# Two-layer attention and expert kernel: the order of VectorE's work at the first score tiles, and which expert weights are split

**Profiler page.** One profiled execution on the slowest core, in us unless ns is written; L12 is line 12 of the kernel. 1 busy time (PEld: TensorE's weight loads), 2 busy tenths in 40 slices (PEclk: granted clock), 3 DMA queues, 4 the chain that ended last, 5 costly groups with the idle time before them and its releaser, 6 DMA issues.

```text
span 517.8 us, 10414 instructions; the slowest of 8 cores (511.8 to 517.8 us)
## 1 busy us (share of the span) xinstructions
PE 486.8 (94%) x3517; PEld 442.1 (85%) x3517; DVE 392.8 (76%) x974; ACT 335.9 (65%) x816; POOL 258.6 (50%) x289
## 2 busy tenths in 40 slices
PE   4886999999999999999999999999999999899995
PEld 4775988989989989898889899999999999677774
DVE  5896778568588697798887843788999997687452
ACT  3874687586598686887876644667867664145463
POOL 2325255165275494585544000977876885324441
PEclk9997999999999999999999999999999999999999
DMA  6661100200300600300001410899798840000000
GB/s 174 177 179 60 42 2 3 79 23 1 103 3 1 224 2 4 100 1 1 1 3 41 163 42 3 311 281 300 262 289 239 277 146 14 2 1 0 2 2 17
DMA packets 24599, 46.25 MB, mean 89 GB/s; under 512 B 3666, under 2 KB 17388, under 8 KB 24548
## 3 DMA queue, kind: packets, MB, share of 16 engines
q1 hardware_dynamic: 24548, 45.59, 28.3%
HBM read 45.37 MB, written 0.22 MB: 88 GB/s over the span
## 4 chain that ended last, share of the span: by engine, by line
PE 73%; DVE 11%; issue 4%; ACT 3%; DMA 3%; POOL 2%; SPq 2%; DVEq 1%; ACTq 0%; POOLq 0%
PE g_banks L66 8%; PE g_banks L68 7%; PE g_banks L67 7%; PE l_psP L676 5%; PE l_psO L66 5%; PE l_psO L68 4%; PE l_psO L67 4%; PE l_psJ L66 3%; PE l_psJ L67 3%; PE l_psJ L68 3%; PE e_psY L66 2%; PE l_psJ L1479 2%; PE e_psY L68 2%; PE e_psY L67 2%; PE l_psJ L717 2%
## 5 line engine op out<-in xcount | busy, mean ns | idle before, releaser
L2195 POOL TENSOR_TENSOR e_gl<-e_gf,e_gh 128x212 fp32r<-128x212 f32 x56 | 50.8, 910 | 50.6 <-ACT e_gh L2023 50.3
L879 ACT ACTIVATE l_pr<-l_pr,l_nm 120x964 f32<-120x964 f32 (+4 forms) x56 | 56.0, 999 | 20.2 <-DVE l_nm L1060 20.1
L1060 DVE CUSTOM_DVE_ANT_0 l_pr<-g_banks,g_mask 120x964 f32<-120x964 f32 (+3 forms) x48 | 55.3, 1152 | 13.5 <-PE g_banks L68 13.4
L887 ACT ACTIVATE l_pth<-l_psP 128x480 fp32r<-128x480 f32 (+2 forms) x78 | 39.8, 545 | 29.3 <-PE l_psP L676 29.3
L66 PE MATMUL l_psO<-l_pth,l_vh 128*128 128x240 f32 (+1 forms) x192 | 56.6, 295 | 1.0 <-DVE l_ptl L1066 0.8
L66 PE MATMUL g_banks<-e_xth,e_uhi 128*128 128x212 f32 x200 | 54.9, 275 | 0.6 <-POOL e_ulo L2201 0.6
L67 PE MATMUL g_banks<-e_xtl,e_uhi 128*128 128x212 f32 x200 | 54.8, 274 | 0.0
L68 PE MATMUL g_banks<-e_xth,e_ulo 128*128 128x212 f32 x200 | 54.7, 274 | 0.0
L67 PE MATMUL l_psO<-l_ptl,l_vh 128*128 128x240 f32 (+1 forms) x192 | 53.1, 276 | 0.0
L68 PE MATMUL l_psO<-l_pth,l_vl 128*128 128x240 f32 (+1 forms) x192 | 53.1, 276 | 0.0
L66 PE MATMUL g_banks<-l_kh,l_qh 128*120 128x512 f32 (+4 forms) x104 | 42.7, 410 | 8.5 <-DVE l_nm L1060 8.3
(11 more groups left out here) (322 smaller groups left out, 1614.0 us busy)
## 6 DMA issues: line engine op xcount, KB each, us to landing
g_w_raw<-in_w_experts SPq DMA_DIRECT2D x28, 768.0 KB, 5.9
c_w_raw<-in_w_experts SPq DMA_DIRECT2D x8, 384.0 KB, 7.4
c_raw<-in_w_qkv_c SPq DMA_DIRECT2D x8, 328.0 KB, 6.7
l_wraw<-in_w_qkv_b SPq DMA_DIRECT2D x4, 512.0 KB, 6.2
l_woraw<-in_w_o_b SPq DMA_DIRECT2D x4, 512.0 KB, 4.4
l_wraw<-in_w_qkv_a SPq DMA_DIRECT2D x4, 512.0 KB, 5.4
l_woraw<-in_w_o_a SPq DMA_DIRECT2D x4, 512.0 KB, 3.6
c_lr<-in_lora SPq DMA_DIRECT2D x12, 112.0 KB, 5.6
```

Of the source, the lines that this page charges most:

```text
L879: act.activation(x, x, ACT.Exp, scale=-1.0, bias=nm[0:r, c:c + 1], accum_out=rs[0:r, s:s + 1]).then_inc(probs, 1)
L887: act.activation(split_probs(pth, s, b), bank_of(s, b), ACT.Copy).then_inc(pt_hi, 1)
L1060: dve.tensor_tensor_reduce(out=pr[0:r, s % NPR, 0:n], in0=psS[0:r, 0:n], in1=m, scale=-1.0, scalar=BIG, op0=ALU.add, op1=ALU.min, accum_ou ...
L2195: pool.tensor_tensor(gl[:, n % RG, :], gf[:, n % G4, :], gh[:, n % RG, :].bitcast(F32), ALU.subtract).then_inc(g_lo, 1)
```

**Starting point.**

- time, median of 3 runs: 516.51 us (515.8 to 519.01)
- profiled execution's own time: 519.57 us
- span of its slowest core (core 5): 517.8 us; the others 511.8 to 514.7
- mean granted TensorE clock: core 5 0.993, core 4 1.000
- TensorE busy: 486.8 us (94%)
- VectorE busy: 392.8 us (76%)
- ScalarE busy: 335.9 us (65%)
- GpSimd busy: 258.6 us (50%)

**Reference program.**

```
x = L0_attn_x                                   # (1, 1024, 256)
xn = _layernorm(x)
s = _L0_attn_ref(xn, ...)                       # 16 heads, 4 key groups, D = 128, causal softmax
g = _silu(_L0_ffn_ref(xn, ...))                 # attention, then 8 experts of width 896
x = x + s * g
...
# inside both attentions
scores = jnp.einsum('bhqd,bhkd->bhqk', q, k) / sqrt(D)
scores = jnp.where(causal, -inf, scores)
o = jnp.einsum('bhqk,bhkd->bhqd', softmax(scores), v)
...
# inside the experts
for e in range(E):
    we = jnp.sum(gates * (top_idx == e), axis=-1)
    ye = silu(ht @ w1[e]) * (ht @ w3[e]) @ w2[e]
    out = out + we[:, None] * ye
```

**Modification.** The first score tile is masked ahead of VectorE's other work of its step (the second already was), and the rotation of the second group's first keys, the low half of the last queries of the first group, the low half of the first values and the low half of the third group's first weights (keys and values) each come a step later. The kept copies of the normed rows go from step 0 to step 43. In the expert stage pairs 15, 20, 24 and 27 are multiplied unsplit too, and the counts of the waits follow the list of split pairs.

```diff
-    AT_SECOND = {"PRODUCT": {4: -7, 5: -6}, "COPY": {4: -7, 5: -5}}
-    ROUNDED_AT, FIRST_VALUES = {(1, 1): -4}, -1
-    V_SPLIT, V_LOW, W_SPLIT, W_MOVED = -2, -1, (-15, -13), {(1, 1): -3, (2, 0): 0, (2, 1): 3}
+    AT_SECOND = {"PRODUCT": {4: -7, 5: -6}, "COPY": {4: -7, 5: -5}, "ROPE": {0: -7}}
+    ROUNDED_AT, FIRST_VALUES, FIRST_VALUES_LOW = {(1, 1): -4, (2, 0): 0}, -1, 0
+    V_SPLIT, V_LOW, W_SPLIT, W_MOVED = -2, -1, (-15, -13), {(1, 1): -3, (2, 0): 1, (2, 1): 3}
+    LOW_MOVED = {(0, 3): 1}
...
-    X_KEPT = 0
+    X_KEPT = 43
...
-        return s % TILES in MASK_FIRST or s >= NO_PRODUCTS or s == MASK_ALSO
+        return s % TILES in MASK_FIRST or s >= NO_PRODUCTS or s in (0, MASK_ALSO)
...
+    def lows(s):
+
+        moved = [ir for ir, at_step in LOW_MOVED.items() if at_step == s]
+        return moved + [ir for ir in at(SPLIT, s) if ir not in LOW_MOVED]
+
+    def values_lows(s):
+
+        return 0 if s == FIRST_VALUES_LOW else group_at(V_LOW, s) or None
...
-                for i, r in at(SPLIT, s):
+                for i, r in lows(s):
                     heads_low(i, r)
...
-                if group_at(V_LOW, s) is not None:
-                    values_low(group_at(V_LOW, s))
+                if values_lows(s) is not None:
+                    values_low(values_lows(s))
...
-    PLAIN, RU, UC, POOL_LEAD, DVE_LEAD = 3, 2, 256, 5, 3
+    RU, UC, POOL_LEAD, DVE_LEAD = 2, 256, 5, 3
+    PLAIN = (0, 1, 2, 15, 20, 24, 27)
+    SPLIT = [i for i in range(E * FT // ExpertWeights.GB) if i not in PLAIN]
...
-                if i >= PLAIN:
-                    if n == PLAIN * GB:
+                if i in SPLIT:
+                    if n == SPLIT[0] * GB:
                         pe.wait_ge(xt_lo, 1)
                     if b == 0:
-                        pe.wait_ge(u_lo, i - PLAIN + 1)
-                        pe.wait_ge(u_rest, i - PLAIN + 1)
+                        pe.wait_ge(u_lo, SPLIT.index(i) + 1)
+                        pe.wait_ge(u_rest, SPLIT.index(i) + 1)
...
-                if (n + DVE_LEAD) % GB == 0 and PLAIN <= i < NG:
+                if (n + DVE_LEAD) % GB == 0 and i in SPLIT:
                     up_weights(i)
```

More of the change, by code:

```diff
@@ L1858, in _ @@
                 sp.wait_ge(w_lo, i - W.ring + 1)
-                if i - W.ring < PLAIN:
+                if i - W.ring in PLAIN:
                     sp.wait_ge(up_s, (i - W.ring + 1) * GB)
                 else:
-                    sp.wait_ge(u_lo, i - W.ring - PLAIN + 1)
-                    sp.wait_ge(u_rest, i - W.ring - PLAIN + 1)
+                    sp.wait_ge(u_lo, SPLIT.index(i - W.ring) + 1)
+                    sp.wait_ge(u_rest, SPLIT.index(i - W.ring) + 1)
                 W.load(sp, i)
@@ L1910, in up @@
                             c = slice((k * 2 + j) * P, (k * 2 + j + 1) * P)
-                            mm = split3(pe, psU[n % NU][:, j * NS:(j + 1) * NS], uhi[:, i % RU, b, c], ulo[:, i % RU, b, c],
+                            mm = split3(pe, psU[n % NU][:, j * NS:(j + 1) * NS], uhi[:, SPLIT.index(i) % RU, b, c], ulo[:, SPLIT.index(i) % RU, b, c],
                                         xth[:, k, :], xtl[:, k, :], k == 0, k == KT - 1)
@@ L2001, in up_weights @@
                 W.wait_loaded(act, i)
-                if i - RU >= PLAIN:
-                    act.wait_ge(up_s, (i - RU + 1) * GB)
-                act.activation(uhi[:, i % RU, :, :], up_block(i), ACT.Copy).then_inc(u_hi, 1)
+                u = SPLIT.index(i)
+                if u >= RU:
+                    act.wait_ge(up_s, (SPLIT[u - RU] + 1) * GB)
+                act.activation(uhi[:, u % RU, :, :], up_block(i), ACT.Copy).then_inc(u_hi, 1)
             def adapters_high(e):
@@ L2036, in _ @@
                     high(n - 2)
-                if n % GB == 1 and PLAIN <= n // GB + 2 < NG:
+                if n % GB == 1 and n // GB + 2 in SPLIT:
                     up_weights(n // GB + 2)
@@ L2061, in up_weights @@
             def up_weights(i):
-                dve.wait_ge(u_hi, i - PLAIN + 1)
-                dve.tensor_tensor(ulo[:, i % RU, :, 0:UC], up_block(i)[:, :, 0:UC], uhi[:, i % RU, :, 0:UC].bitcast(F32),
+                u = SPLIT.index(i)
+                dve.wait_ge(u_hi, u + 1)
+                dve.tensor_tensor(ulo[:, u % RU, :, 0:UC], up_block(i)[:, :, 0:UC], uhi[:, u % RU, :, 0:UC].bitcast(F32),
                                   ALU.subtract).then_inc(u_lo, 1)
@@ L2198, in _ @@
                 i = (n + POOL_LEAD) // GB
-                if (n + POOL_LEAD) % GB == 0 and PLAIN <= i < NG:
-                    pool.wait_ge(u_hi, i - PLAIN + 1)
-                    pool.tensor_tensor(ulo[:, i % RU, :, UC:UP], up_block(i)[:, :, UC:UP], uhi[:, i % RU, :, UC:UP].bitcast(F32),
+                if (n + POOL_LEAD) % GB == 0 and i in SPLIT:
+                    u = SPLIT.index(i)
+                    pool.wait_ge(u_hi, u + 1)
+                    pool.tensor_tensor(ulo[:, u % RU, :, UC:UP], up_block(i)[:, :, UC:UP], uhi[:, u % RU, :, UC:UP].bitcast(F32),
                                        ALU.subtract).then_inc(u_rest, 1)
```

**Estimate beforehand.** After the opening loads TensorE was taken to set the end, on the slowest core. From 516.5 us, 3.8 off for the start and 0.5 added net for the experts gave about 513.2 us, range 510.3 to 516.2.

**Outcome.** The kernel now needs 0.66% less time.

The changed kernel takes 514.18 us (median of 12 runs, 512.47 to 515.91); the kernel before, run beside it, takes 518.0 us. The ratio is 0.9934, 95% interval 0.9914 to 0.9954: 0.66% faster, or about 3.4 us of 518. The profiled execution took 513.99 us, its slowest core (core 1) 512.2 us, the others 509.7 to 511.4. Ratios leave out executions in which the cores of one die ran slower than the others.

The account below looks back on a forecast made before the run.

Parts of the forecast that it names:

- The largest chance, within 1%: Whole kernel: the measured time ends within 1% of the kernel before, chance 0.73; faster by over 1% 0.24, slower 0.03.
- The main cause: Start, slowest core: TensorE waits 4.69 us for the second mask, queued on VectorE behind late third-group weights; moving them removes it.
- Cores in time: Start, core 4, where the same wait is only 1.6 us: fourth score tile 1.5 to 2 us earlier.
- The late core: Start, core 5: fourth score tile 4.5 to 5 us earlier, the slow clock after the wait mostly gone.
- The term of 3.5 to 4 us for the slowest core: Start's gain in total time, set by the slowest core; cut because the median run is less late than the profiled one.
- The unsplit pairs: Expert stage: four pairs, eight steps at 0.25 us, cost TensorE about +2 us; net about +0.5 us.
- What the unsplit pairs relieve: Expert stage: less work for VectorE, GpSimd and ScalarE; TensorE's waits, such as 1.4 us for folded weights, mostly vanish.
- The copies moved to step 43: Kept copies, 1.46 us on VectorE ahead of the second mask: moving them to step 43 should be hidden.

**Why the prediction came out right, and the step of it that failed.**

The forecast was 513.2 us with a range of 510.3 to 516.2, or 0.9936 of the 516.51 us then known; measured were 514.18 us and a ratio of 0.9934. The largest chance, within 1%, was right. That the sum came out is in part luck: about 2.3 us were won at the start where 3.8 were counted, and the experts won 1.15 us where 0.5 were to be lost, two misses of about 1.6 us in opposite directions. So the steps are judged one by one. What moved the measured time most is the place of the third group's weights in VectorE's queue: with their low half behind the second mask, that mask no longer waits for their transfer, and the third score tile starts 3 us earlier on cores whose transfers are in time and 6 us earlier on the latest core of the kernel before. At the end of the start 1.6 and 4.7 us of that are left. The experts' 1.15 us come on top.

**The main cause: right.** The forecast said that VectorE issues the second mask behind the low half of the third group's weights, that a late transfer of these weights therefore holds every later tile, and that this wait goes. With the change, the third score tile started 5.0 us after ScalarE's first rounding of the values on every core, whether the weights came in time or up to 4 us late; before, 8.0 us after it on cores in time and 11.1 on the late core. With that low half alone put back to its old step, all else changed, the ratio was 1.0006, against 0.9934 with it moved: 0.72%, about 3.7 us, as much as the whole gain, part of it a start that came out longer than before. By itself the move gave 0.9981 (0.9959 to 1.0002, which just includes no change) and took the start (from the first rounding of the values to the first row sums) from 21.0 to 20.1 us.

**Cores in time: right in kind, and in size only at the end of the start.** 1.5 to 2 us were expected at the fourth score tile. There the lead was about twice as large: counted from ScalarE's first rounding of the values (33.1 us before, 34.1 after on core 4), that tile came 11.8 us later before and 8.5 after, 3.3 us earlier. Its rows on core 4, before and then after:

```profile
44.87 0.39 PE L66 MATMUL g_banks<-l_kh,l_qh 128*120 128x512 f32 x1
```

```profile
42.61 0.39 PE L66 MATMUL g_banks<-l_kh,l_qh 128*120 128x512 f32 x1
```

Half of that was lost again up to the first row sums, where 1.6 us were left (21.0 to 19.4); the forecast had no such step, so its number fits what was kept by luck. What took the other half was not separated. Of the 1.6 us, 0.95 are the weights and 0.65 the rest of the change at the start, which counts only once the weights are gone: with the weights back, VectorE sat 1.56 us idle for ScalarE between the first mask and them.

**The late core: right in kind, too small at the tile that was named, right in size at the row sums.** 4.5 to 5 us were expected at the fourth score tile. The late core of the kernel before had ScalarE's high half of these weights begun 6.1 us after its first rounding; its fourth tile came 17.0 us after that rounding and its start was 25.7 us. A core of the changed kernel whose transfer had been made late, with 6.0 us, had the tile at 10.8 and a start of 21.0: 6.2 us earlier and 4.7 us shorter. With the transfer made late in both kernels, the start of the same core took 25.8 us without the change and 22.2 with it, 3.6 us, but its weights were 0.4 us later in the second. The remainder is what the forecast itself named, a wait for the product that needs the weights, and it measured 3.13 us there; the slow clock does not go entirely then either, the granted clock from 38 to 51 us being 0.87 after 0.74.

**The term of 3.5 to 4 us for the slowest core: somewhat too large.** The measured 3.4 us less 1.15 for the experts leaves about 2.3 us for the start. Its 1.6 us on every core are shown; that the rest is lateness taken up is borne out by the pair with late transfers, but the interval of the ratio, about 1 us either way, is too wide to size it.

**The unsplit pairs: this step failed.** About +2 us were expected on TensorE, 0.25 us for each of eight steps, and +0.5 net. Measured was a gain of 1.15 us: 114.7 us from the first to the last silu became 113.5, on all cores, and 113.5 again with only the experts changed. The price was mis-sized, about two and a half times too high. It was taken as the length that the timeline shows for eight merged pieces, 1.60 us, but each piece is shown 0.34 us long and the next starts before it ends; the split row was read from start to start, 1.32 us. Read alike, the unsplit products of the changed kernel run as follows (timeline of TensorE, core 4):

```profile
375.04 1.60 PE L1930 MATMUL g_banks<-g_xt,g_w_raw 128*128 128x212 f32 x8
376.32 0.43 PE L66 MATMUL e_psY<-e_whi,e_gh 128*122 128x256 f32 x1
376.83 0.28 PE L66 MATMUL e_psY<-e_whi,e_gh 128*90 128x256 f32 x1
```

From 375.04 to 376.32 are 1.28 us for the eight pieces; with the three products that follow, up to 376.83, they are 1.79 us, where the same stretch of a split step, from 379.47 to 381.16, takes 1.69. So an unsplit step was 0.10 us dearer here, not 0.25. With the four pairs unsplit at 6, 8, 10 and 12 the eight steps cost 0.09 us each as they went by, and 0.55 us together at the end. The Trainium skill, FP8 and Floating Point Precision, section TensorE Precision Notes, counts four passes through the array for true FP32; the split product here makes three. If every pass took the same time, an unsplit step would by that page take a third more, 1.32 x 4 / 3 = 1.76 us, an estimate; 1.42 were measured (1.28, and the 0.14 us by which the products behind it come later), and the measurement decides. The count of passes itself is not contradicted: the trace shows two pieces for each unsplit product, (1.60 - 0.34) / 7 = 0.18 us apart, which with four passes to a product is 0.09 us a pass, against 0.11 us for a piece of the split form. Why an unsplit pass would be the cheaper one was not tried.

**What the unsplit pairs relieve: right in kind, too small beside its price.** The forecast had the waits of TensorE mostly vanish. Those for VectorE's folded weights went from 1.4 to 0.6 us, those for GpSimd's low half from 0.6 to 0.2: 1.2 us by the waits view. That alone would not pay for the unsplit steps and leave 1.15 us. The rest shows in the starts of TensorE's pieces, usually 0.11 to 0.12 us apart: around these waits the kernel before has four larger gaps on core 4. The last of them:

```profile
419.07 0.27 PE L68 MATMUL g_banks<-e_xth,e_ulo 128*128 128x212 f32 x1
420.12 0.36 PE L1950 MATMUL e_psF<-c_lh 128*128 128x256 f32 x1 [0.77 <-DVE c_w_raw L2084]
```

Beyond the usual distance the four gaps are 0.27, 0.73, 0.20 and 0.94 us, 2.1 together, and only one of 0.4 is left after. That is 1.7 us won. Followed from silu to silu, the unsplit pairs 15, 20 and 24 make the stage 0.2 us later each and pair 27 does not, 0.6 in all, which leaves the measured 1.15. The waits are back in full, 1.4 and 0.6, when the same number of pairs is unsplit in the first half of the stage, and the stage then takes 115.2 us.

**The copies moved to step 43: right.** They were to be hidden there, and the middle stretch takes 256.4 to 256.5 us on cores in time, against 256.3 to 256.6 before. No run moved them alone.

**What to carry to other kernels.**

When an engine's queue holds both a result that the busiest engine waits for and work that hangs on a transfer, put the result first: the reordering was worth 1.6 us on a core in time here, and 4.7 at the lateness of the slowest core. Look at all cores, not only at the slowest, since one core's wait of 4.7 us was another's 1.6, and compare late cores at the same lateness. Price a product from start to start of its pieces up to the next instruction, the same way for both forms, and place the dearer form where the helper engines make TensorE wait. Read such a wait from the gap between two starts as well, since the waits view gave 0.77 us where the gap was 0.94 longer than usual.

**What the runs showed of the hardware.**

- The split form with three products costs TensorE nearly what the unsplit one does: 12 pieces in 1.32 us against 8 in 1.28, plus 0.14 us that the next products take longer. Pieces of the split form start 0.11 us apart, the same for 212 columns as for the 256 of the products with the down weights (0.12), so fewer columns did not make them cheaper in proportion.
- TensorE's granted clock fell from its upper level (2.4 GHz) to the lower (1.2 GHz) after it had stood still for 4.7 us: with the transfer late in the kernel before, core 4 had 0.50 of full speed from 45 to 50 us and 0.74 on average from 38 to 51, and its next pieces of 512 columns started 0.43 to 0.55 us apart instead of 0.23 to 0.30. After a stop of 3.1 us the average was 0.87, and after one of 1.6 us it stayed at 1.00. The stop's length alone does not settle it: two cores of the kernel before had 0.87 after 2.3 us, and one with the weights put back 1.00 after 2.7. The Trainium skill, TensorE: Matmul & The Clock Gate, section What's actually happening, has exactly these two levels, set by how busy the array has been; the two levels agree with the rows.
- The low half of the weights on VectorE took 1.35 to 2.98 us for the same two instructions, with GpSimd at work beside it each time. The Trainium skill, GPSIMD Engine Reference, section Key points, has the two share their way into the memory. GpSimd was busy all through the shortest too, so its presence alone does not tell them apart, and no run here took GpSimd's work away: the reason is open.
- With the low half of the third group's weights put back to its old step, the start came out at least 0.6 us longer than in the kernel before and the middle 0.6 us; GpSimd's low half of the values stands a step later there. The cause was not separated.
